# Scores from context times WQ times turned WK, down magnitudes on ScalarE, and three orders moved, in a two-layer gated attention kernel on 8 cores

**Profiler page.** One profiled execution on the slowest core, in us unless ns is written; L12 is line 12 of the kernel. 1 busy time (PEld: TensorE's weight loads), 2 busy tenths in 40 slices (PEclk: granted clock), 3 DMA queues, 4 the chain that ended last, 5 costly groups with the idle time before them and its releaser, 6 DMA issues.

```text
span 75.8 us, 1961 instructions; the slowest of 8 cores (75.2 to 75.8 us)
## 1 busy us (share of the span) xinstructions
PE 66.6 (88%) x531; PEld 55.1 (73%) x531; DVE 59.6 (79%) x280; ACT 42.5 (56%) x80; POOL 34.7 (46%) x50
## 2 busy tenths in 40 slices
PE   1999999989896988998699899799999969989970
PEld 1999768887695976477567667277948958979960
DVE  1373646888887887664799999799999999999930
ACT  0704446699479835536699997979989033000000
POOL 4515700024000003201878999999969997600000
PEclk9999999999999999999999999999999999999999
DMA  0648897997000000000000000000000000000001
GB/s 0 201 118 206 259 202 160 343 290 216 24 4 0 0 9 0 0 0 4 0 0 0 4 9 4 0 0 0 0 0 0 9 0 0 4 0 0 24 11 35
DMA packets 5408, 4.05 MB, mean 53 GB/s; under 512 B 277, under 2 KB 5014, under 8 KB 5398
## 3 DMA queue, kind: packets, MB, share of 16 engines
q1 hardware_dynamic: 5110, 3.80, 18.6%
q10 hardware_dynamic: 288, 0.13, 0.6%
HBM read 3.80 MB, written 0.13 MB: 52 GB/s over the span
## 4 chain that ended last, share of the span: by engine, by line
PE 48%; DVE 21%; issue 15%; ACT 10%; DVEq 1%; ACTq 0%
PE work L710 7%; PE summed L432 7%; DVE weight L1386 6%; PE summed L724 3%; PE ring L724 3%; PE summed L737 2%; PE work L519 2%; ACT sim_hm L803 2%; DVE cand L1348 2%; DVE tail L1327 2%; PE ring L534 2%; ACT sim L803 2%; ACT splitT L803 2%; PE ring L650 1%; DVE second L1357 1%
## 5 line engine op out<-in xcount | busy, mean ns | idle before, releaser
L379 POOL TENSOR_TENSOR weight<-sim 128x1024 f32<-128x1024 f32 (+1 forms) x8 | 13.4, 1695 | 0.0
L330 POOL TENSOR_TENSOR rstd<-var_eps,mhalf 128x1 f32<-128x1 f32 x4 | 2.3, 571 | 16.5 <-DVE var_eps L1087 12.8
L710 PE MATMUL work<-ident,weight 128*128 128x128 f32 x64 | 7.5, 273 | 0.9 <-DVE weight L1386 0.9
L432 PE MATMUL summed<-warm_in 128*128 128x128 bf16 x63 | 6.9, 281 | 1.6 <-DVE warm_in L1043 1.6
L710 PEld LDWEIGHTS work<-ident,weight 128*128 128x128 f32 x64 | 7.0, 141 | 1.3 <-issue 1.3
L710 PE MATMUL summed<-ident,weight 128*128 128x128 f32 x64 | 7.6, 273 | 0.0
L710 PEld LDWEIGHTS summed<-ident,weight 128*128 128x128 f32 x64 | 7.2, 141 | 0.6
L432 PEld LDWEIGHTS summed<-warm_in 128*128 128x128 bf16 x63 | 6.1, 132 | 2.0 <-issue 1.6
L399 POOL TENSOR_TENSOR weight<-weight,mask 128x1024 uint32<-128x1024 uint32 x3 | 7.1, 2372 | 0.7 <-ACT mask L1000 0.7
L1386 DVE SCALAR_TENSOR_TENSOR weight<-ring,theta,weight 128x1024 f32<-128x1024 f32 x5 | 6.3, 1281 | 0.2
L807 ACT ACT_TABLE_LOAD x4 | 5.1, 1283 | 2.2 <-DVE warm_in L1043 2.1
(11 more groups left out here) (227 smaller groups left out, 168.4 us busy)
## 6 DMA issues: line engine op xcount, KB each, us to landing
wq_in<-in_L_ffn_wq SPq DMA_DIRECT2D x2, 512.0 KB, 8.7
down_in<-in_L_ffn_expert_down SPq DMA_DIRECT2D x1, 512.0 KB, 11.2
up<-in_L_ffn_expert_up SPq DMA_DIRECT2D x1, 512.0 KB, 11.1
ffn_in<-in_L_ffn_w_gate SPq DMA_DIRECT2D x1, 256.0 KB, 5.5
ffn_in<-in_L_ffn_w_up SPq DMA_DIRECT2D x1, 256.0 KB, 5.7
ffn_in<-in_L_ffn_w_down SPq DMA_DIRECT2D x1, 256.0 KB, 4.5
keys_in<-in_L_ffn_keys SPq DMA_DIRECT2D x1, 256.0 KB, 6.0
xin<-in_x SPq DMA_DIRECT2D x1, 128.0 KB, 3.0
```

Source lines behind the costliest of these rows:

```text
L379: return tt(weight[:, u, a * NK:b * NK].rearrange("p (i j) -> p i j", j=NK), half[:, 0, a:b].unsqueeze(2).broadcast_to([P, b - a, NK]), ha ...
L432: mm(to, warm_in[:], warm_in[:], start=True, stop=True, skip_group_check=True)
L710: last = mm(sums[t][:, c, :], weight[:, u, c * P:(c + 1) * P], ident[:], start=(at == 0 and c % 4 == 0), stop=(at == HEADS - 1 and c % 4 = ...
```

**Old kernel.**

| what | value |
|---|---|
| time, median of 3 runs (range) | 77.3 us (77.26 to 78.16) |
| the profiled execution: its own time | 77.37 us |
| its span, slowest of 8 cores (range of the cores) | 75.8 us (75.2 to 75.8) |
| mean granted TensorE clock, lowest to highest core | 0.997 to 1.000 |
| TensorE busy with matmuls | 66.6 us (88%), 531 instructions |
| VectorE busy | 59.6 us (79%), 280 instructions |
| ScalarE busy | 42.5 us (56%), 80 instructions |
| GpSimd busy | 34.7 us (46%), 50 instructions |
| chain of waits that ended last | PE 48%, DVE 21%, issue 15%, ACT 10% |

**Computes.**

```python
x = x + tanh(g_xattn[0]) * L0_xattn(layernorm(x), ctx, ctx)   # causal attention
x = x + tanh(g_ffn[0])   * L0_ffn(layernorm(x))               # ternary weights, 8-bit activations
x = x + tanh(g_xattn[1]) * L1_xattn(layernorm(x), ctx)
x = x + tanh(g_ffn[1])   * L1_ffn(layernorm(x))               # product keys, top 16 of 1024 experts

def L0_xattn(for_keys, for_values, for_queries):              # for_keys = layernorm(x), the rest = ctx
    K, V, Q = for_keys @ WK, for_values @ WV, for_queries @ WQ
    score = Q @ K.T / sqrt(128) + causal_mask
    return softmax(score) @ V

def weight_quant(w):
    scale = 1 / clip(mean(abs(w)), 1e-5)
    return clip(round(w * scale), -1, 1) / scale

def L0_ffn(x):                                                # w_gate, w_up: 512x128, w_down: 128x512
    gate = silu(bitlinear(x, w_gate))                         # bitlinear: act_quant(x) @ weight_quant(w).T
    return bitlinear(gate * bitlinear(x, w_up), w_down)

def L1_ffn(x):                                                # wq: 128x2048, keys: 8x32x2x128
    q = (x_norm @ wq).reshape(T, heads, 2, 128)
    sim = einsum(q, keys)                                     # then the top 16 sums of pairs of each head
```

**Modification.** Attention 0: WQ is no longer turned. The turned context is multiplied with WQ (`query`), the result, copied by ScalarE into `qT`, with the turned WK (`query_by_key`), and the copy of that, scaled, with the turned x in `scores`. Only layer 1 is still folded. The sum of magnitudes of w_down is taken by ScalarE (Abs with an accumulator) in place of VectorE. On VectorE the first maximum comes between the magnitudes of gate and up, and the residuals and their sums come ahead of the clamp of the ternary up weights. The second half of wq is turned and copied behind the gate and up products, into `summed` in place of `ring[1]`. The filler counts change, and some turns and copies change their order.

```diff
@@ -175,6 +175,7 @@
         gate_rstd = sb("gate_rstd", [P, T])
         probs = sb("probs", [P, T, SEQ])
         probsT = sb("probsT", [P, T, T, P])
+        qT = xsT[:, 0, :]
         amax = sb("amax", [P, T])
         floor_sq = sb("floor_sq", [P, T])
         half = sb("half", [P, T])
@@ -220,6 +221,7 @@
             "keys_landed", "experts_in", "norm_in", "up_in", "y_out"))
         wq_landed = [sem("wq_low_landed"), sem("wq_high_landed")]
         pick_parts, norm_ready = map(sem, ("pick_parts", "norm_ready"))
+        q_mm, qT_ready, down_abs_ready = map(sem, ("q_mm", "qT_ready", "down_abs_ready"))
 
         pool_const, dve_const, pick_const, gates_mm, gates_ready, w_turned, w_inT_ready, w_qk_mm = map(sem, (
             "pool_const", "dve_const", "pick_const", "gates_mm", "gates_ready", "w_turned", "w_inT_ready", "w_qk_mm"))
@@ -432,13 +434,13 @@
                     mm(to, warm_in[:], warm_in[:], start=True, stop=True, skip_group_check=True)
 
             spare_sum = summed[:, 7, :]
-            spare_value = ring[1][:, 512:512 + P]
+            spare_probs = summed[:, 1, :]
             spare_fold = bank[0][:, 384:512]
 
-            def fold(layer):
-
-                pe.wait_ge(w_inT_ready, layer + 1)
-                mm(ring[1][:, layer * P:(layer + 1) * P], w_inT[:, 2 * layer, :], w_inT[:, 2 * layer + 1, :],
+            def fold():
+
+                pe.wait_ge(w_inT_ready, 2)
+                mm(ring[1][:, P:2 * P], w_inT[:, 2, :], w_inT[:, 3, :],
                    start=True, stop=True).then_inc(w_qk_mm, 1)
 
             def values(layer, w):
@@ -458,23 +460,30 @@
                 pe.wait_ge(res_ready, (layer + 1) * T + t + 1)
                 turn(ring[0][:, t * 512:t * 512 + P], xs[:, t, :], ident[:]).then_inc(xs_turned, 1)
 
-            def project(layer):
+            def query():
+
+                pe.wait_ge(wq0_in, 16)
+                pe.wait_ge(ctxT_ready, 1)
+                mm(ring[1][:, 0:SEQ], w_in[:, 1, :], ctxT[:], start=True, stop=True).then_inc(q_mm, 1)
+
+            def query_by_key():
+
+                pe.wait_ge(w_inT_ready, 1)
+                pe.wait_ge(qT_ready, 1)
+                mm(ring[0][:, 512:512 + SEQ], w_inT[:, 0, :], qT, start=True, stop=True).then_inc(kq_mm, 1)
+
+            def project_tile(t):
 
                 pe.wait_ge(w_qk_ready, 1)
-                pe.wait_ge(xhatT_ready, 1)
-                mm(ring[0][:, 512:512 + SEQ], w_qk[:, 0, :], xhatT[:], start=True, stop=True).then_inc(kq_mm, 1)
-
-            def project_tile(t):
-
-                pe.wait_ge(w_qk_ready, 2)
                 pe.wait_ge(xsT_ready, t + 1)
                 mm(ring[0][:, t * 512 + P:t * 512 + 2 * P], w_qk[:, 1, :], xsT[:, 0, t * P:(t + 1) * P],
                    start=True, stop=True).then_inc(kq_mm, 1)
 
             def scores(q):
                 pe.wait_ge(kqT_ready, 1)
+                pe.wait_ge(xhatT_ready, 1)
                 n = (q + 1) * P
-                mm(scored[0][q][:, 0:n], ctxT[:, q * P:(q + 1) * P], kqT[:, 0:n], start=True, stop=False)
+                mm(scored[0][q][:, 0:n], kqT[:, q * P:(q + 1) * P], xhatT[:, 0:n], start=True, stop=False)
                 mm(scored[0][q][:, q * P:n], identb[:], causal[:], start=False, stop=True).then_inc(scores_mm, 1)
 
             def scores_tile(q):
@@ -555,23 +564,20 @@
 
             pe.wait_ge(pool_const, 10)
             pe.wait_ge(wk0_in, 16)
-            turn(bank[0][:, 0:P], w_in[:, 0, :], ident[:])
-            keep_warm(14, spare_sum)
-            pe.wait_ge(wq0_in, 16)
-            turn(bank[0][:, P:2 * P], w_in[:, 1, :], ident[:]).then_inc(w_turned, 1)
+            turn(bank[0][:, 0:P], w_in[:, 0, :], ident[:]).then_inc(w_turned, 1)
+            keep_warm(18, spare_sum)
             pe.wait_ge(ctx_in, 16)
             for t in range(T):
                 last = turn(bank[1][:, t * P:(t + 1) * P], cin[:, t, :], ident[:])
             last.then_inc(ctx_turned, 1)
+            keep_warm(6, spare_sum)
+            query()
             keep_warm(4, spare_sum)
-            fold(0)
-            keep_warm(2, spare_sum)
             turn_xhat()
-            pe.wait_ge(ctxT_ready, 1)
+            query_by_key()
             pe.wait_ge(v0_in, 16)
             values(0, w_v0[:])
-            project(0)
-            keep_warm(9, spare_sum)
+            keep_warm(3, spare_sum)
             for q in range(T):
                 scores(q)
 
@@ -580,39 +586,38 @@
             mm(ring[0][:, 0:4], ones[0:1, :], gates_in[0:1, :], start=True, stop=True)
             pe.wait_ge(norm_in, 16)
             mm(ring[0][:, 4:5], norm_row[0:1, :], ones[0:1, 0:1], start=True, stop=True).then_inc(gates_mm, 1)
+            turn_probs(0, 0)
             pe.wait_ge(abs_summed, 2)
             mm(ring[1][:, 0:2], ones[:], w_abs[:, 0:2], start=True, stop=True).then_inc(abs_mm, 1)
-            turn_probs(0, 0)
             pe.wait_ge(wq1_in, 16)
             pe.wait_ge(kv1_in, 16)
             pe.wait_ge(dve_const, 4)
             mm(ring[0][:, 512:512 + P], w_in[:, 2, :], centre[:], start=True, stop=True)
             turn(ring[0][:, 512 + P:512 + 2 * P], w_kv1[:, 0:P], ident[:]).then_inc(w_turned, 1)
-            turn_probs(0, 1)
             pe.wait_ge(v_ready, 1)
             values(1, w_kv1[:, P:2 * P])
             attend(0, 0)
+            turn_probs(0, 1)
+            keep_warm(8, spare_probs)
             attend(0, 1)
             pe.wait_ge(gates_ready, 1)
             pe.wait_ge(norm_ready, 1)
             turn_ternary(ring[0][:, 0:512], 0)
             pe.wait_ge(w_mean_ready, 1)
-            fold(1)
-            turn_ternary(ring[0][:, 512:1024], 1)
+            fold()
             pe.wait_ge(keys_landed, 16)
             pe.wait_ge(res_ready, T)
             for i in range(4):
                 last = turn(bank[1][:, i * P:(i + 1) * P], keys_in[:, i // 2, i % 2, :], ident[:])
             last.then_inc(keys_turned, 1)
-            pe.wait_ge(v_ready, 2)
-            keep_warm(6, spare_value)
+            keep_warm(8, spare_probs)
+            turn_ternary(ring[0][:, 512:1024], 1)
+            keep_warm(14, spare_probs)
             turn_wq(0, flat(summed[:]))
-            pe.wait_ge(w_qk_ready, 2)
-            turn_wq(1, ring[1][:])
-            pe.wait_ge(abs_summed, 3)
+            pe.wait_ge(down_abs_ready, 1)
             pe.wait_ge(ternT_ready, 2)
             mm(ring[0][:, 0:1], ones[:], w_abs[:, 2:3], start=True, stop=True).then_inc(abs_mm, 1)
-            keep_warm(6, spare_fold)
+            keep_warm(14, spare_fold)
 
             pe.wait_ge(hq_rounded, T)
             for t in range(T):
@@ -620,16 +625,19 @@
             last.then_inc(hq_turned, 1)
             pe.wait_ge(wqT_ready, 1)
             pe.wait_ge(keysT_ready, 1)
-            keep_warm(12, bank[1][:, 0:P])
+            keep_warm(9, bank[1][:, 0:P])
             pe.wait_ge(hqT_ready, 1)
             pe.wait_ge(w_mean_ready, 2)
             gate_and_up(0)
-            pe.wait_ge(wqT_ready, 2)
+            pe.wait_ge(v_ready, 2)
+            pe.wait_ge(w_qk_ready, 1)
             gate_and_up(1)
+            turn_wq(1, flat(summed[:]))
             fold_keys(0)
             fold_keys(1)
             turn_ternary(bank[1], 2)
             fold_keys(2)
+            pe.wait_ge(wqT_ready, 2)
             turn_down(0)
             turn_down(1)
             turn_hidden(0)
@@ -811,11 +819,15 @@
             act.wait_ge(dve_const, 2)
             load_table(ACT.Exp)
 
-            def fold(layer):
-
-                act.wait_ge(w_qk_mm, layer + 1)
-                nc.scalar.activation(w_qk[:, layer, :], ring[1][:, layer * P:(layer + 1) * P], ACT.Copy,
+            def fold():
+
+                act.wait_ge(w_qk_mm, 1)
+                nc.scalar.activation(w_qk[:, 1, :], ring[1][:, P:2 * P], ACT.Copy,
                                      scale=SCALE).then_inc(w_qk_ready, 1)
+
+            def query():
+                act.wait_ge(q_mm, 1)
+                cp(qT, ring[1][:, 0:SEQ]).then_inc(qT_ready, 1)
 
             def turned_xhat():
                 act.wait_ge(xhat_turned, 1)
@@ -825,9 +837,10 @@
                 act.wait_ge(xs_turned, layer * T + t + 1)
                 cp(xsT[:, layer, t * P:(t + 1) * P], ring[0][:, t * 512:t * 512 + P]).then_inc(xsT_ready, 1)
 
-            def project(layer):
+            def query_by_key():
                 act.wait_ge(kq_mm, 1)
-                cp(kqT[:], ring[0][:, 512:512 + SEQ]).then_inc(kqT_ready, 1)
+                nc.scalar.activation(kqT[:], ring[0][:, 512:512 + SEQ], ACT.Copy,
+                                     scale=SCALE).then_inc(kqT_ready, 1)
 
             def project_tile(t):
                 act.wait_ge(kq_mm, t + 2)
@@ -872,31 +885,33 @@
                                      scale=adeq[:, 0, t:t + 1]).then_inc(silu_ready, 1)
 
             act.wait_ge(w_turned, 1)
-            cp(flat(w_inT[:, 0:2, :]), bank[0][:, 0:2 * P]).then_inc(w_inT_ready, 1)
+            cp(w_inT[:, 0, :], bank[0][:, 0:P]).then_inc(w_inT_ready, 1)
```

(28 more changed lines are left out.)

**Outcome.** Run time went up by 1.4%.

| what | before | after |
|---|---|---|
| time, median of 14 runs each | 77.36 us | 78.44 us |
| ratio to before, 95% interval | 1 | 1.0138 (1.0117 to 1.0159) |
| the profiled execution: its own time | 77.37 us | 78.55 us |
| its span, slowest core | 75.8 us | 77.0 us |

A forecast was written before the change was run, and what follows sets the result against it. The prediction saw a chain of short stages across engines, where a change counts if the next product waits on it. It summed 0.05 + 0.2 + 0.6, less some 0.35, to +0.5 us: 77.8 us, range 76.7 to 78.8.

The forecast's parts named there:

- The scores of attention 0 within 0.3 us of before: Opening: with two 256-column products replacing a fold and one such product, scores start within 0.3 us of the present 9.78.
- The weight mean 0.4 us late: VectorE, opening: one magnitude of up now follows the first maximum, so the weight mean comes about 0.4 us later.
- 0.0 to +0.1 us at the quantised activations: Middle: the later weight mean and the earlier unit cancel, leaving 0.0 to +0.1 us at the quantised activations.
- the removed magnitudes of down: VectorE, between row maxima and unit: magnitudes of down (0.68 us) leave, so the unit can come some 0.45 earlier.
- the later clamp of up: VectorE, middle: the ternary clamp of up (0.43 us) moves behind the residuals; that alone gives nothing to the statistics.
- The first half of wqT 0.2 us late, close to the gate product: ScalarE, middle: with added magnitudes and the clamp's result late, it gives the first half of wqT about 0.2 us later.
- the added magnitudes of down: ScalarE, middle: takes on magnitudes of about 0.7 us, part of why the first half of wqT comes later.
- The second half of wq, 0.4 to 0.9 us of it at the product with down, +0.6 in the sum: Behind the gate: it costs 1.04 us on PE, 1.03 on ScalarE; 0.4 to 0.9 should reach the down product.
- Less 0.35 us for slack: Whole sum: some 0.35 us is taken off for slack that later waits absorb.

**Why the prediction was right in direction and short in size.**

The main cause of the 1.07 us is that the gate product, the first product of the feed-forward part, became 1.0 us late. It comes to stand behind two things that it does not read. One is ScalarE's copy of the first half of wqT, the turned query weights of layer 1, which the change made 1.8 us late. The other is 14 filler products in front of the turn of the rounded activations (before had six there); the copy of that turn, hqT, is what the product does read. With the wait for the wqT copy moved behind the product and those fillers left out, the kernel took 77.45 us, 0.9993 of before (0.9973 to 1.0013), with all the rest of the change in place. With the fillers alone left out it stayed at 1.0138 (1.0074 to 1.0202). With the wait alone moved it took 78.16 and 78.27 us in two runs, of which no ratio is given. On cores whose wqT copy started at the same 19.33 to 19.34 us, the Silu behind the gate product started at (us):

| | 14 fillers kept | left out |
|---|---|---|
| waits for the wqT copy | 21.57 | 21.57 |
| does not wait | 21.24 | 20.58 |

Two paths end at one product; opening one shows the other.

Point by point, the forecast first:

- **The scores of attention 0 within 0.3 us of before.** They came 0.54 us late in the medians over the cores. The chain through context, WQ and turned WK delivers the operand of the scores (the copy `kqT`) 0.44 us later than before, where the folded weights had been ready ahead of the turned x. The values and three fillers, which now stand between that copy and the scores on TensorE, add 0.10. Put on the kernel before alone, this rewriting cost 0.28% (0.12% to 0.43%), 0.2 us; taken out of the changed kernel it gave back 0.4 us (78.19 us, ratio 1.0089).
- **The weight mean 0.4 us late.** It was 0.72 late: 0.54 from the scores, and 0.18 from the new order. The magnitudes of up end behind the first maximum (11.52 on the slowest core), and the product that sums them now stands behind the turn of the first softmax tile (11.62, then 11.76); no run tells the two apart.
- **0.0 to +0.1 us at the quantised activations.** For VectorE this held, by terms that were near: the maximum of the activations came 0.43 us late, and the removed magnitudes of down won back 0.39 (0.45 forecast), so that the unit, the step of the rounding, came 0.04 late. On the way the variance of the residuals was only 0.44 late behind a mean that was 0.72 late. The forecast had put the later clamp of up at nothing there; with the attention rewriting alone, and the order as before, 0.62 at the mean stayed 0.61 at the variance. But the forecast took VectorE's result for the stage's. The turned activations were 0.70 us late, because TensorE was behind fillers.
- **The first half of wqT 0.2 us late, close to the gate product.** This is the step that failed. The copy started 1.80 us late, at 19.28 for 17.48. Its end at 20.3 us is later than the 19.6 at which hqT ended in the kernel before, where the same wait was free: that copy ended at 18.5. ScalarE has no gap from the first ternary copy to the wqT copy, neither before nor after, so the 1.80 us are two terms. The first ternary copy starts 1.19 us late (15.33 for 14.14): 0.54 is there at the scores, and the other 0.65 arises between the scores and this copy, where the second softmax tile was moved back (its maximum behind the magnitudes of up, its turn behind the values and the first attention product). The other 0.61 is the added magnitudes of down, which hold ScalarE from 16.12 to 16.74 on the slowest core. The forecast named the magnitudes with 0.7 us, and still put the copy at 0.2. The clamp of up, 1.7 us later behind the residuals, set none of this, but it is close: the turned weights of up end at 17.04 on TensorE and their copy starts at 17.21, straight behind the copy of the keys.
- **The second half of wq, 0.4 to 0.9 us of it at the product with down, +0.6 in the sum.** The upper end does not follow from the idle times it was worked out from (1.03 less 0.3 is 0.73). Moved alone, it cost nothing: ratio 0.999 (0.9969 to 1.0012). The first hidden tile was 0.3 us late, and the second, bound by VectorE, was not.
- **Less 0.35 us for slack.** The slack was there, but for the wq half only; the late gate product came through whole, since VectorE waits for its Silu and everything follows.

So +0.5 us was forecast and 1.07 measured: inside the range, but more than twice the size. The largest term, +0.6, came from a move that was free, and the one that made the loss stood at +0.2; that the sum still had the right sign is in part luck. The order of the softmax tiles, the clamp and the magnitudes on ScalarE were not run apart. How they share ScalarE's delay is read from the trace, not shown by a run, and what would be won by putting the magnitudes alone back on VectorE stays open.

The Silu table load took 1.28 us on ScalarE, before and after, and the next instruction, the probe, starts as it ends (15.98 + 1.28, then 17.27; 17.93 + 1.28, then 19.22). The Trainium skill, page "ScalarE: Activation LUTs", section "What ACT_TABLE_LOAD costs", gives about 1283 ns for the load, which agrees, and a drain of about 1380 ns with it, which these rows do not show; the rows decide. The added magnitudes brought no load of their own: both kernels have four. The same page of the Trainium skill, section "Table sets: the hidden batching unit", says that abs is in every set, and the trace agrees.

**What to carry to other kernels.**

Before work is moved to an engine with idle time, follow that engine's queue to its next handoff and ask who waits there: ScalarE was 56% busy over the span and had not one gap in the five microseconds that counted. Look for waits that cost nothing today because what they wait for is early, and put each one directly ahead of what truly needs it, behind the critical product. A filler ahead of a wait becomes a delay once the work in front of it gets late: here 14 fillers of 0.94 us held a turn up by 0.65. And when a removal brings nothing, look for a second path that ends at the same instruction.

**What the runs showed of the hardware.**

The same filler product took very different time while the granted clock read 1.00, full speed, all along. The 18 fillers behind the first turn, on the slowest core of the changed kernel, and then the same 18 on core 4 of the run with the 14 later fillers left out:

```profile
4.13 2.12 PE L434 MATMUL summed<-warm_in 128*128 128x128 bf16 x18
...
4.14 1.22 PE L434 MATMUL summed<-warm_in 128*128 128x128 bf16 x18
```

In the chain that ended last they took 1.92 us in the first case (0.107 each) and 1.02 in the second (0.057 each). Both started at the same time, behind the same work, with TensorE busy since 1.6 us; the code ahead of them is the same. The turn of the context starts at 6.05 us in the first case and at 5.20 in the second, the scores at 10.01 and 8.91. So a shift of some tenths in the opening, read from one execution each, is unsafe: over the five profiled kernels with the changed opening the median start of the scores ran from 9.43 to 10.03 us. Later the short time holds on the slowest core too: 14 fillers took 0.94 us and nine took 0.66, so five more cost 0.28, 0.056 each. The granted clock of the rows does not tell the two apart; the mean time of one filler does. The Trainium skill, page "TensorE: Matmul & The Clock Gate", section "Part 1: The HAM clock gate (the "warmup" mystery)", reports 107 ns for such products at first, at 1.2 GHz, and 56 ns later, at 2.4 GHz. Both times agree with the rows; the granted clock, at 1.00 in both, does not show the lower level.

So the price of a filler depends on when it runs. Four more in the opening (18 for 14) cost about 0.4 us at 0.107 each; the turned context shows 0.19 of it in the medians, since the turn of WQ, 0.21 us in the chain of before, is gone. Without the 14 in the middle the turn came 0.65 us earlier (18.80 for 19.45).
